# Spreading the B and C rows of a selective scan by DMA, and three of sixteen B products on GpSimd

**Trace summary.** The page is one execution under the profiler, slowest core; times in us unless marked ns, Lnnn a source line. Parts: engine busy times, 40 slices in busy tenths (PEclk is TensorE's granted clock), DMA queues, the critical chain, the costliest instruction groups (busy, mean ns, idle before and its releaser), DMA issues.

```text
span 1042.3 us, 8297 instructions
## 1 busy us (share of the span) xinstructions
PE 903.0 (87%) x2650; PEld 395.8 (38%) x2650; DVE 721.4 (69%) x898; ACT 552.9 (53%) x882; POOL 418.1 (40%) x185
## 2 busy tenths in 40 slices
PE   6598877997999588898988999898897879899997
PEld 2133222444583133333333333333332326544443
DVE  0799965443322789999899998999997946343122
ACT  2777343001133777576767757676673934344444
POOL 1557534000000467766576666757666630000000
PEclk9799879998899699999999999999998999899999
DMA  7001000500000001000010000000000040000000
GB/s 239 0 1 40 0 1 0 206 1 11 0 1 0 0 1 40 11 0 11 0 41 11 0 11 26 25 0 1 10 1 0 1 161 2 2 0 1 0 1 20
DMA packets 5707, 22.83 MB, mean 22 GB/s; under 512 B 1152, under 2 KB 1280, under 8 KB 4800
## 3 DMA queue, kind: packets, MB, share of 16 engines
q1 hardware_dynamic: 5664, 22.30, 6.0%
HBM read 21.78 MB, written 0.52 MB: 21 GB/s over the span
## 4 chain that ended last, share of the span: by engine, by line
PE 49%; DVE 27%; issue 14%; ACT 8%; POOL 0%; DMA 0%; SPq 0%; DVEq 0%; ACTq 0%
DVE arena L1216 13%; DVE bank L1209 9%; PE bank L416 6%; PE bank L460 6%; PE bank L763 5%; PE bank L785 5%; PE bank L605 3%; PE bank L600 2%; PE bank L647 2%; PE bank L428 2%; PE bank L821 2%; PE bank L694 1%; PE bank L443 1%; DVE arena L1224 1%; PE bank L480 1%
## 5 line engine op out<-in xcount | busy, mean ns | idle before, releaser
L1216 DVE TENSOR_TENSOR_SCAN arena<-ffw,bank 128x512 f32<-128x512 f32 x320 | 371.9, 1203 | 0.8
L1528 POOL TENSOR_TENSOR arena<-arena,ffw 128x1024 f32<-128x1024 f32 x80 | 188.3, 2353 | 131.2 <-DVE arena L1216 111.8
L1528 POOL TENSOR_TENSOR KE_mid<-arena,ffw 128x1024 f32<-128x1024 f32 x80 | 188.1, 2356 | 104.8 <-DVE arena L1216 96.5
L1209 DVE TENSOR_TENSOR bank<-arena,bank 128x512 f32<-128x512 f32 x320 | 203.4, 681 | 34.9 <-PE bank L443 24.8
L936 ACT ACTIVATE ffw<-arena,negA 128x504 f32<-128x504 f32 x320 | 207.9, 706 | 0.4
L942 ACT ACTIVATE ffw<-bank 128x512 f32<-128x512 f32 x160 | 95.0, 594 | 212.1 <-PE bank L447 210.9
L460 PE MATMUL bank<-KE_mid,const 128*128 128x512 f32 x320 | 154.9, 613 | 4.2 <-POOL KE_mid L1528 4.2
L460 PE MATMUL bank<-arena,const 128*128 128x512 f32 x320 | 153.3, 610 | 0.0
L443 PE MATMUL bank<-parts,bc_sel 96*128 96x512 bf16 x160 | 63.7, 398 | 57.9 <-DVE bank L1209 57.8
L460 PEld LDWEIGHTS bank<-KE_mid,const 128*128 128x128 f32 x320 | 61.9, 198 | 79.3 <-issue 65.8
L460 PEld LDWEIGHTS bank<-arena,const 128*128 128x128 f32 x320 | 61.9, 196 | 70.7 <-issue 64.5
(11 more groups left out here) (195 smaller groups left out, 1025.3 us busy)
## 6 DMA issues: line engine op xcount, KB each, us to landing
ffw<-in_w SPq DMA_DIRECT2D x4, 2048.0 KB, 12.0
wconv<-in_conv_w SPq DMA_DIRECT2D x5, 512.0 KB, 4.3
late<-in_late SPq DMA_DIRECT2D x10, 256.0 KB, 2.6
early<-in_early SPq DMA_DIRECT2D x5, 499.0 KB, 3.5
pio<-in_pin SPq DMA_DIRECT2D x1, 1024.0 KB, 11.6
pio<-in_pout SPq DMA_DIRECT2D x1, 1024.0 KB, 13.6
bc_sel<-in_bc_sel SPq DMA_DIRECT2D x1, 768.0 KB, 10.0
arena<-in_iota SPq DMA_DIRECT2D x1, 640.0 KB, 6.9
```

The costliest lines, as they stand in the source:

```text
L1209: V.tensor_tensor(DBU[:, c], DU[h][:, c], BB, ALU.mult).then_inc(dbu_ready, 1)
L1216: V.tensor_tensor_scan(H[n % H_RING][:, c], DA[:, n % DA_RING, c], DBU[:, c], 0.0, ALU.mult, ALU.add).then_inc(scan_done, 1)
L1528: G_.tensor_tensor(G[n % G_RING], H[n % H_RING], CS[n % CS_RING].unsqueeze(1).broadcast_to([P, CH, HALF]), ALU.mult).then_inc(g_ready, 1)
```

**Timings so far.**

| what | value |
|---|---|
| profiled execution, its own time | 1044.13 us |
| its span in the trace | 1042.3 us |
| mean granted TensorE clock | 0.942 of full |
| TensorE matmul busy | 903.0 us (87%) |
| VectorE busy | 721.4 us (69%) |
| ScalarE busy | 552.9 us (53%) |
| GpSimd busy | 418.1 us (40%) |
| DMA bytes, share of the 16 engines | 22.83 MB, q1 6.0% |
| TensorE, VectorE, ScalarE, GpSimd busy in the 65 us from 535 to 600 us | 55.32, 63.37, 44.82, 45.38 us |

**Task.**

```python
# reference, for x of shape (16, 64, 128); state-space blocks written per block
def mamba(x, p):                      # once with layer norm (L0), four times with RMS norm (L1)
    xn = norm(x) ; xp, z = split(xn @ Win)
    u = silu(causal_depthwise_conv(xp, conv_w) + conv_b)        # 256 channels
    dt, B, C = split(u @ Wx, [64, 80])                          # 64, 16 and 16 columns
    delta = softplus(dt @ Wdt + bdt); A = -exp(A_log)
    for t in range(64):                                         # per sequence
        s = exp(delta[t, :, None] * A) * s + delta[t, :, None] * u[t, :, None] * B[t]   # 256 x 16 states
        y[t] = sum over the 16 states of s * C[t]
    return x + ((y + u * D) * silu(z)) @ Wout
x = layernorm(x + L0_attn(x))        # mamba, its own residual kept as well
x = layernorm(x + L0_xattn(x, ctx_512, itok_BxS2xS_0_7))   # 8 dense experts with gates
x = layernorm(x + L0_ffn(x))         # 8 experts, capacity 160
x = layernorm(x + L1_attn(x))        # 4 mamba blocks, then @ Wout + bout
x = layernorm(x + L1_xattn(x, ctx_512))
x = layernorm(x + L1_ffn(x))
```

**Modification.** The projection's 32 rows of B and C are stored to a buffer in device memory and each is loaded again, spread over 128 partitions by the DMA's source pattern, into rings of four buffers in SBUF. TensorE's spreading matmuls, the splitting in three parts and ScalarE's copies of C are gone. ScalarE copies the row of B into one of two PSUM banks for VectorE's products. For states 4, 7 and 11 GpSimd makes the product delta*u*B into an SBUF buffer instead and ScalarE copies it into the banks that the scan reads. The ring of decays shrinks from six to four, and the weights called `early` are now loaded by ScalarE's queue. Calls of the changed functions elsewhere change with them, and TensorE's `spread_b` and `spread_c` are called no more.

```diff
-DA_RING, H_RING, G_RING, CS_RING, EXP_AHEAD = 6, 4, 8, 4, 3
+DA_RING, H_RING, G_RING, ROW_RING, BB_RING, EXP_AHEAD = 4, 4, 8, 4, 2, 3
 YSUM_LAG = 2
 DU_BEHIND = 13
+CONV_AT, LATE_AT = 12, 8
+
+
+POOL_B = (4, 7, 11)
+VEC_B = [n for n in range(NST) if n not in POOL_B]
+NPB, NVB = len(POOL_B), len(VEC_B)
+DBS_BEHIND = {4: 1, 7: 4, 11: 8}
...
-ACT_AT = {"square": 4, "rstd": 5, "conv0": 7, "silu": 8, "split": 10, "mid": 11, "softplus": 13}
-VEC_AT = {"gated": 2, "resid": 4, "xn": 6, "bc_res": 11, "bc_lo": 12}
+ACT_AT = {"square": 4, "rstd": 5, "conv0": 7, "silu": 8, "rows": 10, "softplus": 13}
+VEC_AT = {"gated": 2, "resid": 4, "xn": 6}
...
-        parts = [sb(f"parts{h}", [96, HALF], BF16) for h in range(2)]
-        bc_sel = sb("bc_sel", [96, BCROWS * P], BF16)
+        RW = [sb(f"rows{h}", [96, HALF]) for h in range(2)]
+        gate_sel = sb("gate_sel", [96, NE * P], BF16)
...
-        CS = [ffw_flat[:, (DA_RING * CH + k) * HALF:(DA_RING * CH + k + 1) * HALF] for k in range(CS_RING)]
+        BS, CS = ([ffw_flat[:, (DA_RING * CH + r * ROW_RING + k) * HALF:(DA_RING * CH + r * ROW_RING + k + 1) * HALF] for k in range(ROW_RING)]
+                  for r in range(2))
...
+        DBS = sb("DBS", [P, CH, HALF])
...
-        BB, CC = bank[:, 4], bank[:, 5]
+        BB = [bank[:, 4 + k] for k in range(BB_RING)]
...
+        def VB_(s, n):
+            return s * NVB + VEC_B.index(n)
+
+        def PB_(s, n):
+            return s * NPB + POOL_B.index(n)
+
+        def placed_vec(j):
+            return 2 * T(j // NVB, VEC_B[j % NVB]) + 2 if j >= 0 else 0
+
+        def placed_pool(j):
+            return 2 * T(j // NPB, POOL_B[j % NPB]) + 2 if j >= 0 else 0
+
+        def row_loads(s, n):
+            return 16 * (T(s, n) // ROW_RING + 1)
+
+        stored = nc.dram_tensor("stored_rows", (2, BCROWS, HALF), F32, kind="Internal").ap()
...
+            def store_rows(s):
+                sp.wait_ge(act_prep, act_step(s, "rows"))
+                sp.dma_start(stored[s % 2], RW[s % 2][DTR:96]).then_inc(rw_stored, 16)
+                sp.wait_ge(rw_stored, 16 * (s + 1))
+
+            def spread_rows(s, n):
+
+                j = T(s, n) - ROW_RING
+                if j >= 0:
+                    if j % NST in POOL_B:
+                        sp.wait_ge(dbs_ready, PB_(j // NST, j % NST) + 1)
+                    else:
+                        sp.wait_ge(b_ready, VB_(j // NST, j % NST) + 1)
+                sp.dma_start(BS[n % ROW_RING], stored[s % 2, n].unsqueeze(0).broadcast_to([P, HALF])).then_inc(bs_ready[n % ROW_RING], 16)
+                wait(sp, g_ready, T(s, n) - ROW_RING + 1)
+                sp.dma_start(CS[n % ROW_RING], stored[s % 2, NST + n].unsqueeze(0).broadcast_to([P, HALF])).then_inc(cs_ready[n % ROW_RING], 16)
+
+            def scan(s, conv_layer=None, late_layer=None):
+
+                store_rows(s)
+                for n in range(NST):
+                    spread_rows(s, n)
+                    if late_layer is not None and n == LATE_AT:
+                        sp.wait_ge(vec_fin, fin_step(s - 1, "resid"))
+                        load_late(late_layer, 1 - s % 2)
+                    if conv_layer is not None and n == CONV_AT:
+                        sp.wait_ge(pe_prep, pe_step(s + 1, "conv1"))
+                        load_conv(conv_layer)
+
+            scan(0, conv_layer=1)
+            scan(1)
...
             def dt(s, h, c):
-                if c == 0:
-                    pe.wait_ge(act_prep, act_step(s, "dt_copy"))
-                else:
-                    pe.wait_ge(vec_prep, vec_step(s, "bc_lo"))
-                mm(WK[1 - c], early[0:DTR, E_WDT + c * P:E_WDT + (c + 1) * P], DTR_T[0:DTR], start=True, stop=True).then_inc(pe_prep, 1)
-
-            def spread_b(s, n, h):
-
-                wait(pe, dbu_ready, 2 * T(s, n))
-                if n == 0:
-                    pe.wait_ge(vec_prep, vec_step(s, "bc_lo"))
-                mm(BB, bc_sel[:, n * P:(n + 1) * P], parts[h][:], start=True, stop=True).then_inc(b_ready, 1)
-
-            def spread_c(s, n, h):
-                wait(pe, cs_ready, T(s, n))
-                mm(CC, bc_sel[:, (NST + n) * P:(NST + n + 1) * P], parts[h][:], start=True, stop=True).then_inc(c_ready, 1)
...
-            def split_bc(s, h):
+            def copy_rows(s, h):
                 act.wait_ge(pe_prep, pe_step(s, "xproj"))
-                A(parts[h][0:32], WK[0][DTR:96], ACT.Identity).then_inc(act_prep, 1)
-                A(DTR_T[0:DTR], WK[0][0:DTR], ACT.Identity).then_inc(act_prep, 1)
-
-            def bc_mid(s, h):
-                act.wait_ge(vec_prep, vec_step(s, "bc_res"))
-                A(parts[h][32:64], WK[0][DTR:96], ACT.Identity).then_inc(act_prep, 1)
+                A(RW[h][:], WK[0][0:96], ACT.Identity).then_inc(act_prep, 1)
...
-            def copy_c(s, n):
-                act.wait_ge(c_ready, T(s, n) + 1)
-                wait(act, g_ready, T(s, n) - CS_RING + 1)
-                A(CS[n % CS_RING], CC, ACT.Identity).then_inc(cs_ready, 1)
+            def copy_b(s, n):
+
+                if n in POOL_B:
+                    return
+                j = VB_(s, n)
+                act.wait_ge(bs_ready[n % ROW_RING], row_loads(s, n))
+                wait(act, dbu_ready, placed_vec(j - BB_RING))
+                A(BB[j % BB_RING], BS[n % ROW_RING], ACT.Identity).then_inc(b_ready, 1)
+
+            def place_products(s, n):
+
+                act.wait_ge(dbs_ready, PB_(s, n) + 1)
+                for c in range(CH):
+                    act.wait_ge(scan_done, 2 * T(s, n) - 1 + c)
+                    A(DBU[:, c], DBS[:, c], ACT.Identity).then_inc(dbu_ready, 1)
+
+            def load_early(layer, s):
+
+                act.wait_ge(act_prep, act_step(s, "delta1"))
+                nc.scalar.dma_start(early[:], ins["early"][layer]).then_inc(ld_early, 16)
...
-                    copy_c(s, 0)
+                    copy_b(s, 0)
+                    copy_b(s, 1)
                 for n in range(NST):
-                    if n + 1 < NST:
-                        copy_c(s, n + 1)
+                    if n + 2 < NST:
+                        copy_b(s, n + 2)
                     elif nxt is not None:
-                        copy_c(s + 1, 0)
+                        copy_b(s + 1, n + 2 - NST)
...
-                        if n == ACT_AT["split"]:
-                            split_bc(s + 1, o)
-                        if n == ACT_AT["mid"]:
-                            bc_mid(s + 1, o)
+                        if n == ACT_AT["rows"]:
+                            copy_rows(s + 1, o)
                         if n == ACT_AT["softplus"]:
                             softplus(s + 1, o)
+                            if reload is not None:
+                                load_early(reload, s + 1)
                     if n + EXP_AHEAD < NST:
                         decay(s, n + EXP_AHEAD, h)
+                    if n + 1 in POOL_B:
+                        place_products(s, n + 1)
                     if n + 1 == NST and nxt is not None:
                         for m in range(EXP_AHEAD):
...
-            def bc_res(s, h):
-                vec.wait_ge(act_prep, act_step(s, "bc_hi"))
-                V.tensor_tensor(WK[0][DTR:96], WK[0][DTR:96], parts[h][0:32], ALU.subtract).then_inc(vec_prep, 1)
-
-            def bc_lo(s, h):
-                vec.wait_ge(act_prep, act_step(s, "bc_mid"))
-                V.tensor_tensor(parts[h][64:96], WK[0][DTR:96], parts[h][32:64], ALU.subtract).then_inc(vec_prep, 1)
-
             def mul_b(s, n, h):
 
-                vec.wait_ge(b_ready, T(s, n) + 1)
+                vec.wait_ge(b_ready, VB_(s, n) + 1)
                 if n == 0:
                     vec.wait_ge(du_ready, s + 1)
                 for c in range(CH):
                     wait(vec, scan_done, 2 * T(s, n) - 1 + c)
-                    V.tensor_tensor(DBU[:, c], DU[h][:, c], BB, ALU.mult).then_inc(dbu_ready, 1)
+                    V.tensor_tensor(DBU[:, c], DU[h][:, c], BB[VB_(s, n) % BB_RING], ALU.mult).then_inc(dbu_ready, 1)
...
-                    mul_b(s, n, h)
+                    if n in VEC_B:
+                        mul_b(s, n, h)
...
-                pool.wait_ge(cs_ready, T(s, n) + 1)
+                pool.wait_ge(cs_ready[n % ROW_RING], row_loads(s, n))
                 wait(pool, ysum_done, T(s, n) - G_RING + 1)
-                G_.tensor_tensor(G[n % G_RING], H[n % H_RING], CS[n % CS_RING].unsqueeze(1).broadcast_to([P, CH, HALF]), ALU.mult).then_inc(g_ready, 1)
+                G_.tensor_tensor(G[n % G_RING], H[n % H_RING], CS[n % ROW_RING].unsqueeze(1).broadcast_to([P, CH, HALF]), ALU.mult).then_inc(g_ready, 1)
+
+            def mul_b(s, n):
+
+                pool.wait_ge(bs_ready[n % ROW_RING], row_loads(s, n))
+                pool.wait_ge(du_ready, s + 1)
+                wait(pool, dbu_ready, placed_pool(PB_(s, n) - 1))
```

(76 more changed lines are left out.)

**Predicted.** The prediction took VectorE to bound the scans. From 1042 us it took 33, 10 and 25 us, added 20 for new waits, giving 994, and allowed 2 us for TensorE's relief: 992 us, range 970 to 1014.

**Outcome.** The edit saved 5.1% of the run time.

The changed kernel takes 989.11 us, the median of four runs (987.59 to 993.57), against 1042.79 us before. The ratio is 0.9489 with a 95% interval from 0.9455 to 0.9523, so it is 5.1% faster. The profiled execution took 988.62 us.

The account below looks back on a forecast made before the run.

Parts of the forecast that it names:

- 25 us of waits: Before VectorE's products: its waits for the spreading matmul, 24.8 of the 34.9 us there, go; counted as 25 us gained.
- 10 of subtractions: VectorE's small subtractions for the split rows go, about 0.65 us each, two in eight overlapped stages: 10 us gained.
- 2 of relief for TensorE: In stage 0, TensorE's lighter load was allowed 2 us of gain.
- 33 us saved: States 4, 7 and 11 lose VectorE's two products: 3.42 us becomes 2.33, 1.1 us saved 30 times.
- 20 us of new waits: At state 11, VectorE waits for ScalarE's copy of the product behind silu and other work: 2.5 us in eight stages.
- VectorE is the limit in the scans: Between 535 and 600 us VectorE is busy 63.37 of 65 us; relieving TensorE pays only where VectorE waits for it.
- State 4 was not quite free: States 4 and 7 are placed while the scan before still runs, so their waits were called nearly free.
- Loads one after another: If one queue's loads run serially, a state takes 5.2 us instead of 3.42, about 1325 us; slower had chance 0.09.
- The trip through memory at the two exposed starts: At the two exposed starts, the rows' trip runs beside softplus and delta*u and costs 0 to 2 us.
- GpSimd keeps up: GpSimd gets 30 products of 2.35 us, about 47 us of work in a stage of 57, so it keeps up.

**Why the prediction was right in its sum, and where its parts were not.**

The forecast was 992 us in a range of 970 to 1014, and the time is 989.1. The direction and the size were right, but the spreading was put too low by about 10 us (25 us of waits, 10 of subtractions and 2 of relief for TensorE make 37 us, and the spreading alone brought 46.7) and the three products too high by about 7 (33 us saved less 20 us of new waits make 13 us, and they brought 6.3), and the two errors cancelled for the most part. That the sum came within 3 us is partly luck. (A stage is one mamba block for one half of the tokens. A step is the time from the first scan of one state to the first scan of the next, 3.42 us where nothing holds VectorE up.)

**Main cause of the outcome.** Spreading the rows of B and C by DMA is most of the gain: with it alone, and all products on VectorE, the kernel took 995.4 us against 1042.2, so 46.7 of about 53 us. Gone are VectorE's waits for the spreading matmul (24.8 us), its waits for TensorE's gate sums in stage 1 (7.8 us), and sixteen subtractions of 0.70 us for the split rows in stages that prepare a next one (11.1 us). The three GpSimd products add about 6.3 us in all: states 4 and 7 save 18.0 and state 11 takes 11.6 back.

**VectorE is the limit in the scans, and its waits for the spreading matmul and the small subtractions go: right, but the 25 us of waits do not lie where the sum fits.** In the kernel before, a wait of 2.04 us before state 11's products at 634.33 us ended with such a matmul, which stood behind the projection (L428) and result sums (L460) in TensorE's order. The subtractions (L1196, L1200) took 0.70 us each:

```profile
628.78 3.53 PE L428 MATMUL bank<-arena,early 128*96 128x512 f32 x4
...
632.10 1.97 PE L460 MATMUL bank<-KE_mid,const 128*128 128x512 f32 x4
...
635.79 0.70 DVE L1196 TENSOR_TENSOR bank<-bank,parts 32x512 f32<-32x512 f32 x1 [0.16 <-ACT parts L911]
...
640.21 0.69 DVE L1200 TENSOR_TENSOR parts<-bank,parts 32x512 bf16<-32x512 f32 x1
```

With the spreading by DMA alone the eight stages that prepare a next one fell from 487.4 to 454.3 us, 33 us, close to the forecast's 25 for waits and 10 for the subtractions. But of the 24.8 us of waits, VectorE's timeline puts only 12.6 in these eight stages; 9.7 lie in stage 1 and 2.4 in stage 9. The subtractions are 11.1 us and the waits before them 3.3. The other 6 us lie between the instructions, where these waits and subtractions break up the row of products and scans: the step into state 12 took 4.41 us for 3.42 with one subtraction of 0.69 us in it. The forecast had no term for the waits before the subtractions and for what lies between the instructions. It also allowed 2 us for TensorE's relief in stage 0; no such gain stands out, as stage 0 gained 3.9 us with the spreading alone and the seven others 3.7 to 4.9.

**Stage 1 was missed in part.** The forecast read VectorE's waits off one instruction, the product, so it counted 9.7 us that lie in this stage without placing them there, and left out 7.8 us of waits before the masks, which pick the tokens of one expert for TensorE's gate sums. The stage gained 18.8 us, and 15.2 of them by the spreading alone: all its 18.3 us of waits went, and the eight masks took 14.4 us for 10.2. In the kernel before, the spreading matmul and ScalarE's copy of the C row were links in a closed chain between TensorE and ScalarE, 6.9 us a state: gate sums, sums of the scans' results, the spread of C, its copy, the copies of the gate sums, and gate sums again. VectorE met its end at the mask. Moving the copies of the gate sums ahead of the C copy in the kernel before, with every matmul kept, took the stage from 85.5 to 70.6 us and the kernel from 1042.2 to 1030.9. The trace before shows it in the lengths of the steps: 5.2 us, then mostly 6.4 to 6.9, where others are 3.42.

**Three products gone from VectorE, 33 us less 20 us of new waits: the mechanism right, the net half.** The forecast net of 13 us was 6.3. The wait before state 11 was sized well, at 2.5 us against a mean of 2.6: the step into it is 4.84 us in the mean of eight stages, and 2.24 without a wait. It ended with ScalarE's copies of GpSimd's product, which in stage 6 stood behind 10.4 us of other work of ScalarE. State 4 was not quite free: its step was 2.8 to 3.9 us in stages 3 to 8, where 2.8 has no wait, about 0.5 us in the mean. In stage 9 too the step into state 11 was 4.35 us, which was not counted. Nor did all 30 products save their 1.1 us (1.2 as measured, 3.42 less 2.24): in stages 1 and 9 the step into state 4 is as long with GpSimd's product as without, 5.2 and 7.45 us. In stage 0 a bias addition of VectorE (L1228 in the changed kernel) took 2.25 us beside a GpSimd instruction, for 0.86 with no products on GpSimd, a loss of 1.4 us. And the forecast did not draw the conclusion that lay in its own numbers: a product that saves 1.1 us and brings a wait of 2.5 is a loss. With state 11 back on VectorE the kernel took 977.5 us, 11.6 less than with all three.

**Loads one after another, the way to a slower kernel: it did not happen.** Rows of 256 KB landed in 3.6 us and not 2.6, which one after another would be 7.2 us a state, but they overlapped: 162 GB/s in the stretch from 535 to 600 us with the DMA engines 51% busy, steps of 3.42 us, and with the spreading alone the scans waited 0.1 us in all.

**The trip through memory at the two exposed starts, 0 to 2 us: right,** 1.15 and 0.8 us, 2.0 in all. **GpSimd keeps up: right,** with 56.98 us of work in the 65 from 470 to 535 us; 19.6 of the 22.7 us of waits before VectorE's scans ended with ScalarE's copies, in stage 6 for a product that had been ready 3.6 us earlier. Of the rest, 2.6 us before state 11 of stage 3 ended with GpSimd's product with C, but only 0.1 us after the copy was there.

**What to carry to other kernels.**

Before work is moved to an idle engine, follow the result through every in-order queue that it passes: an instruction that is ready is still late if the engine that must hand it on has a long block before it, and moving it can cost more than it saves. Compare the time per step across stages and not only the waits of the costliest instruction, and place the waits by stage before they are added up. Here steps of 6.9 us, twice those of the other stages, were a closed chain over two engines, and each of two ways to open it, another order on ScalarE and the spreading by DMA, brought the stage to 70.3 to 70.6 us. A long step need not be a chain: the steps of 5.2 us stayed in every run, and VectorE was busy through them (46.97 of 47 us from 97 to 144 us with the gate copies moved ahead). Rows that a matmul spreads can be spread by DMA where the engines' lists are full and buffers are loaded some steps ahead; here that took 46.7 us off 1042.2.

**What was not expected of the hardware.**

VectorE's mask in stage 1 (an instruction with both operands in SBUF) took 1.88 us beside a GpSimd product and 0.69 us without one, from 691 to 1878 ns in the kernel before; with the gate copies moved ahead in the kernel before, one mask starts at 137.33 us beside a product that runs from 136.31 to 138.66, and ends at 139.21, 0.55 us after the product. In the traces of both kernels, of the spreading alone and of the kernel before with the gate copies moved ahead, all 28 masks that started inside a GpSimd product ended 0.55 us after it, which is near the time of a mask by itself. The one mask of the changed kernel that started first, at 123.78 us, kept 0.66 us, and the GpSimd product that started at 123.93 us took 2.72 us for its usual 2.36. The products and scans, which read PSUM for one operand, kept 0.68 and 1.20 us beside the same GpSimd work. The Trainium skill, SBUF — State Buffer, section "SBUF: two separate sides", says that a VectorE instruction with two SBUF inputs and a GpSimd instruction that reads SBUF exclude each other for the whole instruction; the trace agrees, with 1.88 us beside the product and 0.69 without, and with the masks' ends just behind the product's. A mask of 1.88 us on top of a step of 3.42 makes 5.3, close to the 5.2 us of the stage's first part.

The scans' mean was 1203 ns before and 1201 ns after, although the DMA moved 162 GB/s in the stretch from 535 to 600 us of the latter and 5 GB/s in the same stretch of the kernel before. The same page and section says that DMA and engines enter SBUF by separate ports and do not slow each other; the trace agrees for the engines' side, with 1203 and 1201 ns, and no run here shows whether engines slow a DMA.
